# A six-layer decoder: q and k turned by DMA instead of TensorE, expert weights from another queue, another order of segments

### What does this kernel compute?

```python
x = ln(x + L0_attn(x))        # a: 16 heads of 16, rotary q and k, softmax replaced by 1 + s + s*s/2, normalised
x = ln(x + L0_xattn(x, ctx))  # b: 16 heads of 16, keys and values from ctx, softmax, mask
x = ln(x + L0_ffn(x))         # c: 8 experts of 256 -> 512 -> 256 with relu, all computed, the top 2 weighed
x = ln(x + L1_attn(x))        # d: delta rule in chunks, short convolutions, FIR filters of 3 and 31 taps, gates
x = ln(x + L1_xattn(x, ctx))  # e: 16 heads of 16, no projections, softmax
x = ln(x + L1_ffn(x))         # f: 256 -> 704 -> 256, inputs and weights rounded to a grid of eight magnitudes
```

### What was edited?

- q and k are turned by DMA transposes that SyncE issues, eight for each attention layer and sequence: four for heads 0 to 7 (q and k, two token tiles each) and four for heads 8 to 15. Each head has 128 instead of 102 columns in `split` for it. The scores of heads 0 to 7 wait for the first four, those of heads 8 to 15 for the others. The TensorE transposes and their bank copies for q and k go; the second turn of q in b and e stays on TensorE.
- The loads of the experts' weights are issued by ScalarE, in its own stream, instead of SyncE.
- BODY has another order.
- On VectorE the sums over taps (L1790) and the layer norm statistics wait for the instruction that wrote the operand, instead of for the last one of a group.
- Buffers: `yd` shares the place of `fshort`, `f_sc` lies in the buffer of the attention weights, and the identity blocks are made by GpSimd in each pass instead of copied.

```diff
@@ -32,6 +32,7 @@
 MASK0, MAX0, SLOT = QK, QK + 3, QK + 6
+PITCH = P
 VS = 32
@@ -49,9 +50,10 @@
 PT_SLOTS = 8
+HALVES = 2
 W_SLOTS = 2
 CONSTANTS_MASK = 7
-CONSTANTS = 54 - 4 * (LEVELS - 2) + 2
+CONSTANTS = 54 - 4 * (LEVELS - 2)
 SETUP_V = 6
@@ -98,16 +100,16 @@
 BODY = """
-e_in e_part1 e_part2 d_in c_in e_turnq e_turnk c_gate e_max0 d_proj e_max1 c_comb e_max2 c_up0a e_max3 c_up0b e_shift
-e_again c_down0a e_score0 e_score1 e_weigh0 e_score2 d_conv d_silu e_weigh1 c_down0b e_score3 d_token e_weigh2
-e_weigh3 c_up1a d_norm e_out c_up1b c_down1a d_chan a_norm e_res d_gram a_proj e_apply f_in a_rope d_blocks d_grams
-f_up0 a_part1 f_up1 a_part2 c_down1b a_turnq c_up2a c_up2b c_down2a f_round0 d_fir0 d_place c_down2b a_turnk c_up3a
-c_up3b c_down3a f_round1 d_fir1 c_down3b c_up4a c_up4b d_fir2 f_down d_fir3 f_res d_one4 f_apply d_fir4 a_score0
-c_down4a a_score1 d_two4 a_weigh0 a_score2 a_weigh1 c_down4b a_score3 a_weigh2 a_weigh3 d_twb4 d_one5 a_out d_fir5
-b_in d_two5 b_ctx a_res c_up5a a_apply c_up5b b_x d_twb5 d_one6 d_fir6 d_two6 b_proj b_part1 d_sums c_down5a d_scan0
-b_part2 c_down5b d_scan1 c_up6a b_turnq b_turnk d_scan2 b_max0 d_scan3 b_max1 d_turn d_gate d_gated b_max2 c_up6b
-b_max3 b_shift d_logit c_down6a b_again d_weight c_down6b b_score0 d_mix b_score1 c_up7a c_up7b b_weigh0 b_score2
-b_weigh1 c_down7a b_score3 b_weigh2 b_weigh3 d_ms d_out b_out d_res c_down7b d_apply c_res b_res c_apply b_apply
+e_in e_part1 c_in e_part2 d_in c_gate e_turnq e_turnk d_proj c_comb e_max0 c_up0a e_max1 c_up0b e_max2 e_max3 c_down0a
+e_shift e_again d_conv e_score0 e_score1 e_weigh0 e_score2 d_silu e_weigh1 c_down0b e_score3 e_weigh2 e_weigh3 d_token
+e_out c_up1a c_up1b a_norm c_down1a e_res a_proj e_apply f_in a_rope c_down1b f_up0 a_part1 d_norm f_up1 a_part2
+c_up2a c_up2b d_chan c_down2a a_turnq f_round0 a_turnk d_gram c_down2b d_blocks c_up3a c_up3b c_down3a f_round1
+d_grams d_fir0 d_place d_fir1 f_down f_res f_apply a_score0 c_down3b a_score1 d_fir2 c_up4a a_weigh0 a_score2 d_fir3
+a_weigh1 a_score3 a_weigh2 a_weigh3 c_up4b a_out b_in c_down4a b_ctx d_one4 d_fir4 a_res d_two4 a_apply c_down4b
+c_up5a d_twb4 d_one5 b_x c_up5b d_fir5 d_two5 b_proj d_twb5 b_part1 c_down5a d_one6 d_fir6 d_two6 d_sums b_part2
+c_down5b d_scan0 b_turnq c_up6a d_scan1 c_up6b d_scan2 b_turnk c_down6a d_scan3 b_max0 c_down6b d_turn b_max1 d_gate
+d_gated b_max2 c_up7a b_max3 b_shift c_up7b d_logit c_down7a b_again d_weight c_down7b b_score0 d_mix b_score1
+b_weigh0 b_score2 b_weigh1 b_score3 b_weigh2 b_weigh3 d_ms d_out b_out c_res d_res c_apply d_apply b_res b_apply
 """.split()
@@ -217,8 +216,6 @@
     at("b_proj", ("b_q", 0))
-    turned("b", "turnq", "qT")
-    turned("b", "turnk", "kT")
     attention("b", True)
@@ -336,9 +333,9 @@
                 s.rest = sb(f"rest_{g}", [P, T, 2 * H, HD])
-                s.split = sb(f"split_{g}", [P, T, 2, H, SLOT], BF16)
-                s.qT = sb(f"qT_{g}", [SLOT, H, S], BF16)
-                s.kT = sb(f"kT_{g}", [SLOT, H, S], BF16)
+                s.split = sb(f"split_{g}", [P, T, 2, H, PITCH], BF16)
+                s.qT = sb(f"qT_{g}", [P, H, S], BF16)
+                s.kT = sb(f"kT_{g}", [P, H, S], BF16)
                 s.v = sb(f"v_{g}", [P, T, H, VS])
@@ -386,6 +382,7 @@
         fshort, flong, qn, kn, kb, vb, vt, uu, dd = (sub(2, S) for _ in range(9))
+        yd = fshort
         beta = sb("beta", [P, T, DH])
@@ -402,7 +399,7 @@
         f_hT = flat_pt[:, (T + 1) * FF:(T + 1) * FF + FCH * S].rearrange("p (c s) -> p c s", c=FCH)
-        f_sc = sb("f_sc", [P, 2, FF // BLK])
+        f_sc = flat_pt[:, (T + 1) * FF + FCH * S:(T + 1) * FF + FCH * S + 2 * (FF // BLK)].rearrange("p (a k) -> p a k", a=2)
 
@@ -423,6 +420,8 @@
                       ("p1", "r1", "p2", "p3", "copies") + (("src",) if l != "e" else ("v",)) + (("shift",) if l != "a" else ())}
+            att[l]["turned0"] = signal(f"{l}_turned0", 4, 16)
+            att[l]["turned1"] = signal(f"{l}_turned1", 4, 16)
         c_diff = signal("c_diff", 1)
@@ -520,22 +519,35 @@
 
+            def turn_heads(b, l, last, half):
+
+                if half == 0:
+                    sp.wait_ge(*att[l]["p3"](b))
+                    sp.wait_ge(*att[l]["copies"](b))
+                    sp.wait_ge(*PS.filled(*last))
+                n = H // HALVES
+                for i, dst in enumerate((at_.qT, at_.kT)):
+                    for t in range(T):
+                        sp.dma_start_transpose(dst[:, half * n:(half + 1) * n, t * P:(t + 1) * P],
+                                               at_.split[:, t, i, half * n:(half + 1) * n, :].rearrange("p h d -> p (h d)")
+                                               ).then_inc(*att[l][f"turned{half}"].up)
+
+            def turns(b, l, last):
+                yield f"{l}_turnq"
+                turn_heads(b, l, last, 0)
+                yield f"{l}_turnk"
+                turn_heads(b, l, last, 1)
+
             def layer_a(b):
...
                 sp.dma_start(ctxf[:, :, :], at(d["ctx"], b)).then_inc(*ctxf_in.up)
-
-            def layer_c(b):
-                for e in range(E):
-                    yield "c_in" if e < W_SLOTS else f"c_up{e - 1}a"
-                    slot = e % W_SLOTS
-                    before = (e - W_SLOTS, b) if e >= W_SLOTS else (E + e - W_SLOTS, b - 1)
-                    sp.wait_ge(*PS.filled(f"c_h{before[0]}_1", before[1]))
-                    sp.dma_start(c_w1[:, slot], d["c_w1"][e].rearrange("(c p) n -> p c n", p=P)).then_inc(*c_w1in[slot].up)
-                    sp.wait_ge(*PS.filled(f"c_y{before[0]}", before[1]))
-                    sp.dma_start(c_w2[:, slot], d["c_w2"][e].rearrange("(c p) n -> p c n", p=P)).then_inc(*c_w2in[slot].up)
+                yield from turns(b, "a", ("e_s15", b - LAG["e"]))
+
+            def layer_b(b):
+                yield from turns(b, "b", ("a_s15", b))
 
@@ -562,13 +574,14 @@
                 sp.dma_start(ctxb[:, :, :], at(d["ctx"], b)).then_inc(*ctxb_in.up)
+                yield from turns(b, "e", ("b_s15", b + LAG["e"] - 1))
 
...
 
-            batches(sp, {"a": layer_a, "c": layer_c, "d": layer_d, "e": layer_e, "f": layer_f})
+            batches(sp, {"a": layer_a, "b": layer_b, "d": layer_d, "e": layer_e, "f": layer_f})
             sp.wait_ge(*stored(NB - 1))
@@ -667,7 +677,9 @@
                 step = lambda ins: link(ins)
-                step(pool.tensor_copy(blkT, eye))
+                step(pool.memset(blkT, 0.0))
+                step(pool.affine_select(out=blkT, in_=blkT, compare_op=ALU.not_equal, fill=1.0, base=0,
+                                        pattern=[[1, BB], [-1, BB]], channel_multiplier=0))
                 pool.wait_ge(*d_blocks_in(b))
@@ -731,20 +743,9 @@
 
-            def turn_qk(b, l, a, n):
-                yield f"{l}_turnq"
-                pe.wait_ge(*att[l]["p3"](b))
-                pe.wait_ge(*att[l]["copies"](b))
-                for i in range(4):
-                    split_turn(b, l, a, n, f"{l}_qT", 0, i)
-                yield f"{l}_turnk"
-                for i in range(4):
-                    split_turn(b, l, a, n, f"{l}_kT", 1, i)
-
             def maxima(b, l, a, g):
-                if g == 0:
-                    for i in range(4):
-                        pe.wait_ge(*PS.taken(f"{l}_kT{i}", b))
+                if g % 2 == 0:
+                    pe.wait_ge(*att[l][f"turned{g // 2}"](b))
                 for h in range(4 * g, 4 * g + 4):
@@ -852,12 +853,10 @@
                 to_tokens(b, "a_v", xTf, a_wv)
-                yield from turn_qk(b, "a", a, QK)
                 for g in range(4):
                     yield f"a_score{g}"
-                    if g == 0:
-                        for i in range(4):
-                            pe.wait_ge(*PS.taken(f"a_kT{i}", b))
+                    if g % 2 == 0:
+                        pe.wait_ge(*att["a"][f"turned{g // 2}"](b))
                     yield from heads(b, "a", a, g, QK, True)
@@ -1262,10 +1255,6 @@
                 part_copies(b, "b", a, qs, ks, 2)
-                yield "b_turnq"
-                turned(b, a, "b_qT", a.qT, SLOT)
-                yield "b_turnk"
-                turned(b, a, "b_kT", a.kT, SLOT)
                 yield "b_again"
@@ -1274,8 +1263,19 @@
 
+            def load_expert(b, e):
+
+                slot = e % W_SLOTS
+                before = (e - W_SLOTS, b) if e >= W_SLOTS else (E + e - W_SLOTS, b - 1)
+                act.wait_ge(*PS.filled(f"c_h{before[0]}_1", before[1]))
+                act.dma_start(c_w1[:, slot], d["c_w1"][e].rearrange("(c p) n -> p c n", p=P)).then_inc(*c_w1in[slot].up)
+                act.wait_ge(*PS.filled(f"c_y{before[0]}", before[1]))
+                act.dma_start(c_w2[:, slot], d["c_w2"][e].rearrange("(c p) n -> p c n", p=P)).then_inc(*c_w2in[slot].up)
+
             def layer_c(b):
                 yield "c_in"
+                for e in range(W_SLOTS):
+                    load_expert(b, e)
                 evac(b, "c_xT", xTc[:, :, :])
@@ -1293,6 +1293,8 @@
```

(52 more changed lines are left out.)

### What does the profiler show before the change?

One profiled execution on the slowest core, in us unless ns is written; L12 is line 12 of the kernel. 1 busy time (PEld: TensorE's weight loads), 2 busy tenths in 40 slices (PEclk: granted clock), 3 DMA queues, 4 the chain that ended last, 5 costly groups with the idle time before them and its releaser, 6 DMA issues.

```text
span 4018.6 us, 58753 instructions
## 1 busy us (share of the span) xinstructions
PE 3319.1 (83%) x22532; PEld 2516.8 (63%) x22532; DVE 2621.5 (65%) x5927; ACT 1637.0 (41%) x3066; POOL 341.3 (8%) x696
## 2 busy tenths in 40 slices
PE   1678988889898988889898888989898888978664
PEld 0356766767676676767576676767576676756442
DVE  4324667685776767676676768577676768666653
ACT  1433453444435354443435354443535344442311
POOL 1000101010100101010100101010010101010100
PEclk9788999999999999999999999999999999999776
DMA  2011202111111112111111111111111211111000
GB/s 71 22 58 48 64 28 63 35 56 43 40 49 42 55 35 59 40 51 43 38 56 38 54 35 57 42 46 48 43 48 35 64 35 56 43 34 49 9 6 3
DMA packets 185713, 175.03 MB, mean 44 GB/s; under 512 B 59208, under 2 KB 147936, under 8 KB 185440
## 3 DMA queue, kind: packets, MB, share of 16 engines
q1 hardware_dynamic: 185440, 171.27, 14.2%
HBM read 156.55 MB, written 14.68 MB: 43 GB/s over the span
## 4 chain that ended last, share of the span: by engine, by line
PE 51%; DVE 28%; ACT 10%; issue 6%; POOL 3%; DMA 1%; PEld 0%; SPq 0%; PEldq 0%; DVEq 0%; POOLq 0%; ACTq 0%
PE bank L697 18%; PE bank L932 6%; ACT pt_f L1194 5%; DVE nm_f L1571 5%; PE bank L731 5%; PE bank L785 4%; DVE region L1790 4%; PE bank L765 3%; ACT qT_f L1215 2%; PE bank L1014 2%; PE bank L778 1%; PE bank L752 1%; PE bank L1093 1%; PE bank L1025 1%; POOL rn L666 1%
## 5 line engine op out<-in xcount | busy, mean ns | idle before, releaser
L1194 ACT ACTIVATE pt_f<-bank 128x512 f32<-128x512 f32 x768 | 416.2, 594 | 281.8 <-PE bank L765 280.1
L932 PE MATMUL bank<-c_w,c_hb 128*128 128x256 f32 x2048 | 509.4, 388 | 9.8 <-PEq L1167 6.4
L697 PE MATMUL bank<-xTc,c_w 128*128 128x256 f32 x2048 | 485.6, 386 | 15.6 <-DVE yc L1723 14.5
L1790 DVE SCALAR_TENSOR_TENSOR region<-vpad,cols,region 128x256 f32<-128x256 f32 x1024 | 450.5, 481 | 15.4
L932 PEld LDWEIGHTS bank<-c_w,c_hb 128*128 128x128 f32 x2048 | 377.4, 192 | 97.1 <-issue 25.8
L697 PEld LDWEIGHTS bank<-xTc,c_w 128*128 128x128 f32 x2048 | 381.4, 192 | 77.7 <-DVE yc L1723 20.2
L1293 ACT ACTIVATE c_hb<-bank,cols 128x256 f32<-128x256 f32 x512 | 215.0, 471 | 476.6 <-PE bank L697 476.6
L1571 DVE TENSOR_REDUCE nm_f<-bank 128x2 f32<-128x512 f32 x512 | 315.6, 683 | 127.6 <-PE bank L752 125.5
L731 PE MATMUL bank<-identb,split_f 128*102 128x128 bf16 (+1 forms) x4096 | 291.8, 239 | 113.8 <-DVE split_f L1556 72.7
L765 PE MATMUL bank<-qT_f,kT_f 102*128 102x256 bf16 (+1 forms) x1536 | 276.8, 282 | 115.7 <-ACT pt_f L1194 92.7
L731 PEld LDWEIGHTS bank<-identb,split_f 128*102 128x102 bf16 (+1 forms) x4096 | 279.3, 142 | 144.3 <-DVE split_f L1556 86.0
(11 more groups left out here) (310 smaller groups left out, 5470.8 us busy)
## 6 DMA issues: line engine op xcount, KB each, us to landing
c_w<-in_c_w SPq DMA_DIRECT2D x256, 512.0 KB, 3.9
gram_scratch<-region SPq DMA_DIRECT2D x32, 256.0 KB, 2.2
x<-in_x SPq DMA_DIRECT2D x16, 256.0 KB, 4.4
x<-in_ctx SPq DMA_DIRECT2D x16, 256.0 KB, 4.5
ctxb<-in_ctx SPq DMA_DIRECT2D x16, 256.0 KB, 4.3
out_dram<-x SPq DMA_DIRECT2D x16, 256.0 KB, 2.2
region<-gram_scratch SPq DMA_DIRECT2D x128, 8.0 KB
inverse_scratch<-region SPq DMA_DIRECT2D x32, 64.0 KB
```

Of the source, the lines that this page charges most:

```text
L697: mm = pe.matmul(out_ap, l, r, start=(i == 0), stop=(i == len(pairs) - 1))
L932: mm = pe.matmul(PS[use][:, t * D:(t + 1) * D], c_hb[:, k, t * P:(t + 1) * P], c_w2[:, e % W_SLOTS, k, :], start=(k == 0), stop=(k == HC - 1))
L1194: act.activation(dst, PS[use].rearrange("p (c s) -> p c s", c=c), func, **kw).then_inc(*PS.drained(use))
L1790: ins = dve.scalar_tensor_tensor(dst[:, c, :], x, w_[:, c, k:k + 1], dst[:, c, :], ALU.mult, ALU.add)
```

### How fast was the old version?

| | before |
|---|---|
| median of 3 runs | 4020.27 us (4013.6 to 4021.18) |
| profiled execution | 4020.32 us, span 4018.6 us |
| TensorE matmul busy | 3319.1 us (83%) |
| VectorE busy | 2621.5 us (65%) |
| ScalarE busy | 1637.0 us (41%) |
| GpSimd busy | 341.3 us (8%) |
| DMA | 175.03 MB, queue busy 14.2% of 16 engines |
| mean granted TensorE clock | 0.932 |

### What was predicted before the run?

The prediction took the kernel to be bound by a chain moving between engines, with PE busy 83% of the span. 4020 - 210 + 96 gave about 3905 us, with 8 chances in 10 between 3770 and 4110.

### Faster or slower?

Change in run time: -4.0%.

The kernel after takes 3856.7 us (median of 5 runs, 3851.4 to 3862.81), the kernel before in the same comparison 4020.27 us. The ratio is 0.9595 (95% interval 0.958 to 0.9611): 4.05% faster, 163.6 us less. The forecast was 3905 us, between 3770 and 4110.

The account below looks back on a forecast made before the run.

Parts of the forecast that it names:

- What the removal is worth: On the path, 3072 of 4096 turns and their copies go: 151 us of turns, 60 us of copies, 210 us gained.
- What the transposes add: Eight transposes per layer on one queue add 2 us of PE waiting in each of 48 layers: 96 us back.
- One after another at 2.2 us: Ahead of the first scores, four 256 KB transposes in turn take 9 us, against 8 us for turns and copies.
- The way to slower: Small rows make each transpose hold the queue 4.5 us: 8 us uncovered per layer, 384 us, giving 4195 us; slower 0.29.
- Weight loads and VectorE waits: ScalarE issues 256 weight loads mostly in idle time; interleaved VectorE sums gain little, L1790 waiting 15.4 us in all.

### Why was the prediction right, and which of its terms was mis-sized?

The kernel became faster because three quarters of the bf16 transposes of q and k (the turns) left TensorE, and because the new order gives TensorE other work while the DMA transposes run. Neither is worth anything alone. With the turns put back on TensorE and the new order kept, the kernel took 4112.7 us; with the DMA transposes and the old order 4163.6 us; both are slower than the 4020.3 us before. Together they take 3856.7 us.

**What the removal is worth: right in its sum, not in its split.** The prediction took 210 us off the path, as three quarters of the share that the turns had in the chain (5%) and 60 us for their copies. With everything else equal, in the old order, the kernel took 4024.9 us with the turns on TensorE and 3821.8 us with those turns left out and no DMA transpose in their place: 203 us. TensorE's busy time fell by 206.7 us between the two (3351.0 to 3144.3) and its idle time hardly moved (679.9 to 683.7 us). So the price of the turns was TensorE's own time for them, which the busy time of the group gave nearly alone: three quarters of 291.8 us is 219 us. The copies on ScalarE and VectorE were worth little beside it: by this the prediction's 151 us of turns was too small and its 60 us of copies too large, and that the two errors met in 210 us is luck. Some of the 219 us comes back, as the turns had also raised TensorE's clock for what follows them: the 24 matmuls of layer d's projection took 5.35 us at a granted clock of 1.00 with the turns in front, and 7.35 us at 0.50 and then 0.78 without them. Over the kernel this group went from 87.5 to 116.7 us and the score maxima from 150.4 to 168.6 us.

**What the transposes add: the mis-sized term.** The prediction allowed 2 us of new waiting in each of 48 layers, 96 us. The kernel after is 35 us slower than the old order without transposes (3856.7 and 3821.8 us), 0.7 us for each layer. Its trace has 58.8 us of TensorE waits for them, in 14 places, 54.1 us of them in the first 320 us and the last pass, where the pipeline fills and drains, and 4.7 us in between. So a fixed 2 us for each layer was also the wrong form: with all layers under way the new order covers the transposes almost wholly. The forecast was 48 us too slow (3905 and 3856.7 us): this term was 61 us too large (96 and 35), the first 7 us too large (210 and 203), and the rest of the change, counted as nothing, measured 5 us (4024.9 less 4020.3, inside its interval); 61 - 7 - 5 is 49. The 35 us hold the transposes and the new order's own effect together; they aren't separated, since the new order wasn't run without transposes.

**One after another at 2.2 us: wrong in form.** The prediction had each of four transposes of 256 KB wait for the one before. In the trace of the kernel after SyncE issues one every 1.33 us, and the fourth lands 3.4 us after its issue if nothing disturbs it, so four take 7.4 us (3 times 1.33 and 3.4), against 9 us in the forecast. In the stretch of layer b looked at they take 12 us, as the fourth lands after 8.09 us. The weight loads delayed it: two of 512 KB had just been issued on ScalarE's queue. With the loads back on SyncE's queue, where they come behind the first four transposes, each of the four landed within 3.4 us of its issue in the same stretch, and TensorE did not wait. In the kernel after TensorE was busy for 11.15 of 12.2 us there, with layers c and d, and waited 0.70 us for the transposes.

**The way to slower was real, and the order is what stood against it.** The prediction named transposes that outlast the segments between the split and the scores, with 4195 us. In the old order just this happened, at 4163.6 us, but not by small rows that hold the queue for 4.5 us each. The old order has 1.88 us of TensorE work at that place in layer e, and four transposes took 12.3 us there beside four weight loads of 512 KB, against 7.4 us undisturbed; TensorE waited 9.10 us for them in the stretch looked at, and 280 us in 35 waits over the kernel for the first maxima alone. That the two times are near each other is luck. The transposes cost 342 us in that order, and together with the new order 35 us. How much of the 342 us comes from the weight loads beside them is open, as that order wasn't run with the loads on SyncE's queue.

**The clock is part of the price of waiting.** In the old order with transposes the granted clock was 1.00 (2.4 GHz) in 8 us of which TensorE was busy for 7.48. Behind 8 us with 3.31 us of work it was 0.50 (1.2 GHz), for 16 us in which TensorE was busy for 1.88 and 1.97 us. The eight maxima right behind the wait took 1.89 us there, and 1.05 us in the kernel after, at 1.00. Over the whole kernel the clock was 0.884 against 0.918 after, and the same 19,460 TensorE matmuls took 3193.1 us instead of 3140.6. That is 52.5 us of the 303.5 us between the profiled spans of the two orders (4154.7 and 3851.2 us), 36.4 us of it in the maxima (190.8 and 154.4 us); the other 251 us are idle time (961.6 against 710.6 us). The Trainium skill, TensorE: Matmul & The Clock Gate, Part 1, says that activity releases a throttle that is otherwise on; the trace agrees, with 1.00 ahead of the gap and 0.50 in it.

**Weight loads and VectorE waits: as forecast, nothing that shows.** With only these parts of the change, and the turns on TensorE in the old order, the kernel took 4024.9 us, ratio 1.0004 (0.9985 to 1.0023) to the kernel before. With the loads back on SyncE and all the rest of the change it took 3863.8 us against 3856.7, with ratios whose intervals overlap (0.9598 to 0.963, and 0.958 to 0.9611): SyncE waits 1066.5 us for splits ahead of transposes in that kernel and still loads in time.

**The new order is made for one thing.** With the turns on TensorE it is 88 us slower than the old one (4112.7 and 4024.9 us). TensorE's idle time is 757.1 us there and 679.9 us in the old order, and the largest part of the difference is its wait for VectorE's rounding in layer f, 143.7 and 76.0 us. Why that wait is only 64.6 us in the kernel after, with the same order, was not tried.

### What carries over to other kernels?

Moving work from a busy engine to DMA can pay by that engine's busy time in it, here 203 us for 207 us of matmul time, but only if the in-order stream has independent work between the point where the DMA may start and its first reader: look at how many us of other work stand there, and compare them with the issues plus one landing, not with the transfer alone. Look too at what else is on the DMA engines then: four transposes take 7.4 us undisturbed, and took 12 us beside weight loads from another queue. Move the order together with the mechanism, and judge neither by itself: here each alone made the kernel slower (4112.7 and 4163.6 us), and both together 164 us faster. When such a wait is uncovered, add to it the lower clock at which TensorE starts again (eight matmuls in 1.89 instead of 1.05 us here), and expect a part of any TensorE work that is taken away to come back in the same form.

### What did the runs show of the hardware?

- A DMA transpose of 128 by 1024 bf16, 256 KB, holds the issuing queue for 1.33 us and lands after 3.4 us at the median; with an eighth of the data it still takes 1.23 us and 2.4 us. So most of it is a fixed price. Beside weight loads from another queue it took up to 6.4 us and 10.8 us.
- Transposes move data slower than plain loads. SyncE's queue took 19.0% of 16 engines in 3851.2 us, and 3.5% in 4111.7 us where it had no transposes and no weight loads; the difference, 588 us, is 1.53 us for each of 384 transposes, 171 GB/s (262,144 bytes each). This is an estimate, as the queue's other transfers are taken to be the same in both. The weight loads took 11.4%, 1.72 us for 524,288 bytes, 306 GB/s. With no weight load under way, transposes back to back moved 189 GB/s with the 16 engines fully busy (a stretch of 4 us in the kernel with the loads on SyncE). There are 1056 more packets for each transpose (591,192 less 185,713, by 384). The Trainium skill, Advanced Engine Details and Errata, X-Bar Transpose (TRN2), states that transposes are as fast as other DMAs on this chip; the measurement differs and decides.
- The Trainium skill, VectorE: DVE Perf Modes, The three transpose paths, gives 1309 ns for one 128 by 128 transpose by DMA. Here one instruction turns eight such tiles and takes 1.33 us of its queue and 3.4 us to landing, where eight times the figure would be 10.5 us; with one tile it takes 1.23 and 2.4 us. So the figure can't be taken once for each tile of an instruction.
- Transposes on one queue and weight loads on another delay what is under way on the first. The gram blocks' store of 256 KB, right behind eight transposes on SyncE's queue, lands in 6.3 us with the weight loads on ScalarE's queue and in 2.4 us with them on SyncE's. With the loads on ScalarE's queue it lands in 2.2 us without transposes and in 2.3 us with transposes of an eighth of the bytes.
- Work that fills TensorE keeps the clock up for what follows: the same 24 fp32 matmuls took 5.35 us behind 64 turns (granted clock 1.00) and 7.35 us without them (0.50, then 0.78).
